# Expert stage of a token-routed feed-forward kernel: the order of gate/up matmuls, transposes and down matmuls

### What does this kernel compute?

```python
# x: 16384 tokens x 512; E = 32 experts, CAP = 512 slots each, I = 256
xe = gather(X, slots)                       # (E, 512, 512)
h  = silu(einsum('ecd,edi->eci', xe, W1)) * einsum('ecd,edi->eci', xe, W3)
ye = einsum('eci,eid->ecd', h, W2)
out[token] += weight * ye[slot]             # then the shared expert and the residual
```

### Which lines change?

On TensorE both halves of `up` come first, then the transposes and down chunks in the order t0 t1 d0 t2 d1 t3 d2 d3. On ScalarE `widen_down` and the second `tanh` come before the transposed chunks, and the second `hidden_hi` behind the first of them. On VectorE `hidden_lo` 0, `gate` 1 and `hidden` 1 follow `hidden` 0 directly; then `turned_lo` and `weighted` alternate, with `hidden_lo` 1 behind `turned_lo` 0. The operations, their tiles and the waits in front of each are unchanged.

```diff
--- before.py
+++ after.py
@@ -1605,22 +1605,14 @@
             t, u, d = at(TURN), at(UP), at(DOWN)
             if u is not None:
                 up(u, 0)
-            if d is not None:
-                down(d, 0)
-            if t is not None:
-                turn(t, 0)
-            if d is not None:
-                down(d, 1)
-            if t is not None:
-                turn(t, 1)
-                turn(t, 2)
-            if u is not None:
                 up(u, 1)
-            if t is not None:
-                turn(t, 3)
-            if d is not None:
-                down(d, 2)
-                down(d, 3)
+            for i in range(CHUNKS):
+                if t is not None and i == 0:
+                    turn(t, 0)
+                if t is not None and i < 3:
+                    turn(t, i + 1)
+                if d is not None:
+                    down(d, i)
 
         pe.wait_ge(ident_ready, 1)
         expert_steps(step)
@@ -1656,17 +1648,16 @@
             if u is not None:
                 tanh(u, 0)
                 hidden_hi(u, 0)
+                widen_down(u)
+                tanh(u, 1)
             if t is not None:
                 turned_hi(t, 0)
+            if u is not None:
+                hidden_hi(u, 1)
+            if t is not None:
                 turned_hi(t, 1)
                 turned_hi(t, 2)
-            if u is not None:
-                tanh(u, 1)
-                widen_down(u)
-            if t is not None:
                 turned_hi(t, 3)
-            if u is not None:
-                hidden_hi(u, 1)
 
         act.activation(ident_r[:, :], ident[:, :], ACT.Copy).then_inc(ident_ready, 1)
         expert_steps(step)
@@ -1712,28 +1703,16 @@
             if u is not None:
                 gate(u, 0)
                 hidden(u, 0)
-            if d is not None:
-                weighted(d, 0)
-            if u is not None:
                 hidden_lo(u, 0)
-            if t is not None:
-                turned_lo(t, 0)
-            if d is not None:
-                weighted(d, 1)
-            if t is not None:
-                turned_lo(t, 1)
-                turned_lo(t, 2)
-            if u is not None:
                 gate(u, 1)
                 hidden(u, 1)
-            if t is not None:
-                turned_lo(t, 3)
-            if d is not None:
-                weighted(d, 2)
-            if u is not None:
-                hidden_lo(u, 1)
-            if d is not None:
-                weighted(d, 3)
+            for i in range(CHUNKS):
+                if t is not None:
+                    turned_lo(t, i)
+                if u is not None and i == 0:
+                    hidden_lo(u, 1)
+                if d is not None:
+                    weighted(d, i)
 
         expert_steps(step)
 
```

### What does the profiler show before the change?

One profiled execution on the slowest core, in us unless ns is written; L12 is line 12 of the kernel. 1 busy time (PEld: TensorE's weight loads), 2 busy tenths in 40 slices (PEclk: granted clock), 3 DMA queues, 4 the chain that ended last, 5 costly groups with the idle time before them and its releaser, 6 DMA issues.

```text
span 1763.4 us, 31933 instructions
## 1 busy us (share of the span) xinstructions
PE 1637.7 (93%) x9056; PEld 1022.2 (58%) x9056; DVE 1378.9 (78%) x3486; ACT 1066.6 (60%) x2368; POOL 1253.6 (71%) x1104
## 2 busy tenths in 40 slices
PE   5999999999999999999999999999658999999990
PEld 4566666566666666666666666655335555555550
DVE  4678988987998888798888879999736777777770
ACT  4767777767677676777767677775323444444440
POOL 2327777777777777777677777778677887778864
PEclk8999999999999999999999999999879999999995
DMA  7656776676777767668667667887449899898765
GB/s 251 148 130 161 181 167 177 162 178 159 161 190 166 168 172 169 156 162 191 167 158 171 169 158 166 184 208 163 111 130 303 159 176 189 179 206 152 107 88 71
DMA packets 474532, 293.75 MB, mean 167 GB/s; under 512 B 342643, under 2 KB 385397, under 8 KB 474356
## 3 DMA queue, kind: packets, MB, share of 16 engines
q1 hardware_dynamic: 429300, 239.03, 53.4%
q0 software_dynamic: 45056, 52.67, 18.9%
HBM read 135.06 MB, written 110.17 MB: 139 GB/s over the span
## 4 chain that ended last, share of the span: by engine, by line
PE 60%; DVE 10%; issue 10%; DMA 7%; ACT 5%; SPq 3%; POOL 3%; ACTq 0%; POOLq 0%; DVEq 0%
PE O_ps L500 13%; PE S_ps L485 12%; PE G_ps L527 5%; PE GE_ps L1559 4%; PE UE_ps L1559 4%; PE U_ps L527 4%; PE YE_ps L1599 4%; DMA out<-ye,idx_far 3%; PE PREP_ps L566 3%; PE PREP_ps L583 2%; DMA pt_l<-p_l 2%; PE G_ps L537 2%; PE U_ps L537 2%; POOL out L1534 1%; SPq L397 1%
## 5 line engine op out<-in xcount | busy, mean ns | idle before, releaser
L913 POOL DMA_INDIRECT slot_table<-tok_line,slot x480 | 509.5, 1061 | 131.9 <-issue 128.8
L922 POOL TENSOR_TENSOR xt_l<-xt,xt_h 128x512 fp32r<-128x512 f32 x128 | 164.8, 1287 | 160.8 <-ACT xt_h L758 160.8
L795 ACT ACTIVATE prob<-S_ps,rs 128x512 f32<-128x512 f32 x128 | 88.0, 688 | 256.2 <-DVE S_ps L1261 254.1
L485 PE MATMUL S_ps<-a_h,xt_h 128*128 128x512 f32 x512 | 212.0, 414 | 2.4 <-DVE m_l L1237 2.4
L500 PE MATMUL O_ps<-m_h,pt_h 128*128 128x512 f16 x512 | 197.0, 385 | 15.0 <-DMA pt_l<-p_l 14.7
L485 PE MATMUL S_ps<-a_h,xt_l 128*128 128x512 f32 x512 | 201.1, 393 | 0.0
L485 PE MATMUL S_ps<-a_l,xt_h 128*128 128x512 f32 x512 | 200.8, 392 | 0.0
L500 PE MATMUL O_ps<-m_l,pt_h 128*128 128x512 f16 x512 | 195.8, 382 | 0.0
L500 PE MATMUL O_ps<-m_h,pt_l 128*128 128x512 f16 x512 | 195.6, 382 | 0.0
L937 POOL TENSOR_TENSOR prob<-prob,rsum 128x512 f32<-128x512 f32 x128 | 135.7, 1060 | 78.1 <-DVE rsum L1292 72.0
L1534 POOL DMA_INDIRECT out<-ye,idx_far x80 | 125.6, 1570 | 52.2 <-issue 28.4
(11 more groups left out here) (245 smaller groups left out, 4772.3 us busy)
## 6 DMA issues: line engine op xcount, KB each, us to landing
xt<-in_xT SPq DMA_DIRECT2D x128, 256.0 KB
xr<-in_x SPq DMA_DIRECT2D x64, 512.0 KB, 4.0
x2aug<-x SPq DMA_DIRECT2D x128, 256.0 KB
out<-xr SPq DMA_DIRECT2D x64, 512.0 KB, 3.5
up_more<-in_w SPq DMA_DIRECT2D x36, 256.0 KB, 4.8
slot_table<-tok_line,slot POOLq DMA_INDIRECT x512, 2.5
up_w<-in_w SPq DMA_DIRECT2D x28, 256.0 KB, 5.2
down_more<-in_w SPq DMA_DIRECT2D x18, 256.0 KB, 6.6
```

Of the source, the lines that this page charges most:

```text
L485: last = pe.matmul(S_ps[t % 2][:, :], left[:, kc, :], right[:, b % 2, kc, :], start=(m == 0), stop=(m == 3 * KD - 1))
L795: act.activation(prob[:, t % 2, :, :], S_ps[t % 2][:, :].rearrange("p (h j) -> p h j", h=H), ACT.Exp, scale=rs[:, q % 2, 0, t % 2:t % 2 + ...
L913: pool.indirect_dma_start(table, bass.IndirectOffsetOnAxis(ap=slot[:, g % 2, i, q:q + 1], axis=0), tok_line[:, g % 2, i, :], None, bounds_ ...
L922: pool.tensor_tensor(xt_l[:, t % 2, :, :], xt[:, t % 2, :, :], xt_h[:, t % 2, :, :].bitcast(F32), ALU.subtract).then_inc(xt_lo, 1)
```

### How fast was the old version?

| | |
|---|---|
| time, 3 runs | 1763.31 us median (1763.21 to 1765.35) |
| profiled execution | 1765.18 us, its span 1763.4 us |
| busy over the span | TensorE 93%, VectorE 78%, ScalarE 60%, GpSimd 71% |
| busy, 1450 to 1500 us (expert stage) | TensorE 47.53, VectorE 36.84, ScalarE 21.81, GpSimd 39.32 us of 50 |
| granted TensorE clock, 1350 to 1700 us | 1.00 of full speed (2.4 GHz) |

### What was predicted before the run?

The prediction took the kernel to end on GpSimd's scatter chain, with TensorE 23 us in hand: 29 longer steps add 30.5 us, the lag absorbs 23, so plus 7.5 us gives 1771 us, range 1762 to 1780.

### What happened to the run time?

Slower: a run takes 1.0% more time than it did.

The changed kernel takes 1781.36 us, median of six runs (1779.06 to 1784.44), against 1763.42 us before in six runs: ratio 1.0103, 95% interval 1.009 to 1.0116. That is 18 us more. The profiled execution has a time of 1783.20 us and a span of 1781.4 us, against 1763.4 us. TensorE's busy share over the whole span stays 93% (1652.7 us, 15 us more), though from 1450 to 1500 us it is busy for 46.05 us instead of 47.53. VectorE's busy time is the same (1378.3 and 1378.9 us), and the granted TensorE clock is 1.00 from 1350 to 1700 us in both. Up to 1290 us both kernels are alike (TensorE busy 1240.98 and 1241.37 us). All ratios here compare fast runs: one of the ten runs of the first experiment took 3319.82 us, the other nine 1758.75 to 1767.69 us, and its ratio leaves that one out.

The account below looks back on a forecast made before the run.

Parts of the forecast that it names:

- The step: TensorE's repeated expert step: laid out from single durations at 13.8 us, 1.05 more, 30.5 us over 29 steps.
- The wait before the fourth transpose: In TensorE's expert step: the second low split ends at 10.8 us, so the fourth transpose waits some 0.7 us.
- No operation added, wait of 0.6 us taken away: In the expert step: no operation added or removed; the wait of about 0.6 us before the third transpose goes.
- The lag: GpSimd's scatter chain: the last scatter starts 23.1 us after its data; this absorbs 23 us of the growth.
- TensorE has 23 us in hand: At the kernel's end: it ends on the scatter chain, so TensorE can run 23 us later without cost.
- The way to the other side: Expert step: VectorE and ScalarE overlap more, growth under 0.75 us, scatters stay last, 1763 us; same time 0.19.

Follow-up runs that it names:

- the first experiment: The changed kernel with VectorE's low split of the fourth transposed chunk put ahead of the third down chunk's scaling: 1763.67 us, ratio 1.0009 against the kernel before.

### Why was the prediction right on the step and wrong on the time?

**The main cause.** The kernel became 18 us slower because each of 29 expert steps of TensorE grew from 12.76 to 13.88 us, 32.5 us in all, of which the chain of scatters, which had run behind its data, absorbed 14.5 us. Most of the growth has one origin: in VectorE's new order the low split of the fourth transposed chunk stands behind the scaling of the third down chunk, that scaling waits for TensorE, and the next step's gate matmuls wait for the split. With these two operations exchanged, and all else of the change kept, the step was 13.00 us and the kernel as fast as before (ratio 1.0009, 0.9997 to 1.0022).

**The step: right, with some luck in the terms.** The prediction laid a step out from single durations and named the chain: third down chunk, its scaling, the last low split, the next gate matmuls. It gave 13.8 us and 1.05 us of growth; measured were 13.88 and 1.12 us. It put the first low split at 8.1 us and the end of the last at 13.8 us of the step; the trace has 8.03 us (1512.24 against the head at 1504.21) and 13.61 us, and the gate matmuls 0.26 us later. The wait before the fourth transpose was given as 0.7 us; the profile shows 0.32 us. The second low split ended at 10.58 us instead of 10.8, and TensorE came to that wait later than laid out, at 10.41 us, having stood 0.16 us before the third transpose. These errors of 0.2 to 0.4 us partly cancelled.

**Why the order matters and not the load.** VectorE was busy 32 to 35 us of every 50 us in the expert stage of the changed kernel, and stood still for 0.43 us among the eight operations behind the up matmuls, for most of it while the input of the last split lay ready. The Trainium skill, page "PSUM — Partial Sum Buffer", section "Engine vs sequencer instructions", says that the queues of ScalarE, VectorE and GpSimd are strict first in, first out. By that rule nothing behind a waiting operation can start, and the trace agrees: input ready at 1516.08 us, split at 1517.14 us. Moving the second hidden half's split behind all eight, with the third scaling still ahead of the last low split, gave a step of 13.44 us and a ratio of 1.0048; so that piece is worth 0.44 us and the exchange 0.88 us. Together that is more than the growth of 1.12 us, and both at once weren't tried.

**No operation added, wait of 0.6 us taken away: nearly right, and too little.** The wait before the third transpose shrank from 0.60 to 0.16 us, but waits of 0.32 and 0.72 us came in before the fourth transpose and the gate matmuls. Also TensorE's new order can't be judged without the others: alone, with ScalarE's and VectorE's old orders, it made the kernel 1.0948 times as long (1928.10 us).

**The lag: the step that failed.** "TensorE has 23 us in hand" was read at the last expert, whose first scaled chunk was ready 23.1 us before its scatter. But the last expert's down matmuls come with no transposes and no up matmuls of a further expert beside them, 8 us after those of expert 30, so its data is early by chance of the tail. Every scatter waits for the one before and each has four chunks, so each chunk has a lag of its own, and the one that is used up first counts. The first chunk of expert 30 had 18.9 us. The change also scales that chunk later in its step, 9.98 us behind the step's first gate matmul instead of 5.25; these 4.7 us the prediction left out, and they leave 14.2 us. The third chunk, whose place in the step hardly changes, had 15.0 us at expert 29 (15.0 to 15.8 us from expert 17 on; experts before had less, 4.5 us at expert 4, but fewer of the longer steps lay ahead of them). So there were 14 to 15 us in hand and not 23. A single delay of 31.3 us put in front of the last expert's gate matmuls showed the same from another side: it cost 14 to 20 us (ratio 1.0097), where a lag of 23.1 us would have left 8.2. The lag is a figure of one execution: ahead of that delay the orders are those of the kernel before, and there the third chunk of expert 29 had 16.1 us.

The sum with measured terms, along the wait that ends last in the changed kernel: the first scaled chunk of expert 30 is ready 36.0 us later (1750.10 against 1714.12: 32.5 us of growth, plus 4.7 us for its place in the step, less 1.2 us of an earlier start of the stage in this execution). Less the lag of 18.9 us, plus 0.9 us, the least from data to scatter (1750.10 to 1750.97), makes 18.0 us, the difference of the spans; from there to the last scatter both kernels take the same 12.23 us. The prediction had 30.5 - 23 = 7.5 us. Of the 10.5 us between, 4.1 are the lag read at the wrong expert, 4.7 the place of the first chunk, 2.0 the growth and 0.9 the least from data to scatter, less 1.2 for the start.

**The way to the other side.** It was to be a growth below 0.75 us, at which the scatter chain would still end last. At a step of 13.00 us (the two operations exchanged), a growth of 0.24 us, nothing was lost, and at 13.44 us (the hidden half's split last), a growth of 0.68 us, already half a per cent. But in the trace of the second of these kernels no scatter near the end stood for its data (at least 4.0 us lay between them): the scatters themselves followed each other more slowly, 13.55 us apart instead of 13.26. So the pace of the scatter chain is not a constant either, and what slowed it is not known.

**A theory that fell on the way.** As the sum above goes over the first chunk, it seemed that without its 4.7 us the loss would have been 13 to 14 us. A kernel with all old orders and a step longer by 1.10 us took as long as the changed one (1780.63 and 1779.68 us). There the third chunk holds the scatters: for expert 29 its scatter starts 0.87 us after its data (1735.63 and 1736.50 us). In the changed kernel that chunk is scaled 30.3 us later (1739.26 against 1708.97), and alone it would give 30.3 - 15.0 + 0.9 = 16.2 us, so that the first chunk's new place adds only some 2 us to it.

What stays open: the 0.24 us by which the step with the exchange is still longer than before weren't traced to one wait; it keeps waits of 0.18 and 0.36 us before its third and fourth transpose. Open is also why the scatters followed each other more slowly at a step of 13.44 us.

### What carries over to other kernels?

When engines run fixed orders against each other, put an operation that another engine's next stage waits for ahead of any operation that itself waits for that engine, even where both look ready at about the same time. Slack between two chains has to be read on every link that joins them, chunk by chunk, less what the change moves that link back in its step; the last item of a pipeline, which has no neighbours, is the worst place to read it. Reorder all engines of a stage together, and judge the step by the waits in front of the slowest engine, as the busy share over the span stayed at 93% here.

### What did the runs show of the hardware?

- In the kernel with TensorE's new order alone, TensorE waits 2.21 and 1.53 us in every step, and its granted clock was 0.80 to 0.84 over stretches of 50 us. In one step it was 0.56 and 0.59 in the two stretches of 4 us from the first wait's end (1520 to 1528 us) and 1.00 before and after; in the step before, the down matmuls behind the first wait still took 0.39 us and the slower ones (0.76 us) came behind the second, at 1504.64 us. In the changed kernel, whose waits are 0.16, 0.32 and 0.72 us, the clock stayed 1.00. The long waits cost, beside their own length, an estimated 2 us of slower matmuls per step.
- VectorE's operations are recorded with 0.68 to 0.69 us, yet start 0.60 to 0.61 us apart (1512.24, 1512.85, 1513.45). The Trainium skill, page "Perfetto Trace Analysis", section "Optimizing Scalar/DVE Operations", says that of an operation's fixed overhead the profiled latency has about twice what keeps the engine busy, since the half that acknowledges the write overlaps with the next instruction. The trace agrees that neighbours overlap, by 0.08 us here; what fills these 0.08 us it does not show. Where the next operation needs the result of the one before, the starts are 0.78 us apart (gate and hidden product, 1746.58 and 1747.36).
